# Where the results of two sparse experts layers are reordered: scattered by the layer, or gathered by the next attention

## What was changed

With `scattered` false, which both layers now use, a slot's result is stored by SyncE as one plain transfer into `slot_results`, in slot order. No result is scattered, read back or added in the experts block, and no norm is made there. The next `narrow_project` gets a `Fetch`: its GpSimd program gathers the results of a batch by 8 indirect transfers, with the slot positions `pos_i` as indices, 128 rows of 512 bytes each; VectorE adds them before it normalises the batch. There are two buffers for the batches. In GpSimd's program the gather of batch b + 1 stands ahead of the low parts of batch b. In layer 3's attention the low parts are made by VectorE instead (`low_parts`). The first loads of queries and keys for the attention itself stand after the last batch instead of after batch 2. The buffers `sy` now lie in the memory of `xnT_all`, and the memory of the read-back is taken in the projections' scope.

```diff
@@ -787,7 +793,7 @@
-    early = net.normed
+    early = 0
 
     with nc.Block() as block:
...
@@ -817,15 +824,25 @@
                     dve.tensor_tensor(full[:, b % 2, i], turned[:, 0, :], turned[:, 1, :], ALU.add).then_inc(sem(f"{name}_full"), 1)
                     dve.wait_ge(sem(f"{name}_full"), b + 1)
 
-            lead = early + 1 if early else 2
-            for b in range(early, lead):
+            def low_parts(b):
+                for i, (name, hi, lo) in enumerate(sides):
+                    at = slice(b * S, (b + 1) * S)
+                    dve.wait_ge(sem(f"{name}_high"), b + 1)
+                    dve.tensor_tensor(lo[:, at], full[:, b % slots, i], hi[:, at].bitcast(F32), ALU.subtract).then_inc(sem(f"{name}_parts"), 1)
+
+            lead = 2
+            for b in range(lead):
                 norm(b)
             for b in range(B):
                 if page:
                     rotate(b)
-                if lead + b < B:
-                    norm(lead + b)
-            dve.wait_ge(sem("xn_ready"), B - early)
+                elif not fetch.scattered:
+                    low_parts(b)
+                if b + lead < B:
+                    norm(b + lead)
+            dve.wait_ge(sem("xn_ready"), B)
+            if not page and not fetch.scattered:
+                dve.wait_ge(sem("k_parts"), B)
 
         @block.gpsimd
         def _(pool):
...
@@ -833,12 +850,16 @@
             pool.memset(k.v[:], 0.0).then_inc(sem("zeroed"), 1)
             pool.wait_ge(sem("zeroed"), 1)
             pool.memset(k.v[:, :, :, :, HD:HD + 1], 1.0).then_inc(sem("zeroed"), 1)
+            if not fetch.scattered:
+                fetch.gather(pool, 0)
             for b in range(B):
+                if not fetch.scattered and b + 1 < B:
+                    fetch.gather(pool, b + 1)
                 at = slice(b * S, (b + 1) * S)
-                for i, (name, hi, lo) in enumerate(sides):
+                for i, (name, hi, lo) in enumerate(sides if page or fetch.scattered else ()):
                     pool.wait_ge(sem(f"{name}_high"), b + 1)
                     nc.gpsimd.tensor_tensor(lo[:, at], full[:, b % slots, i], hi[:, at].bitcast(F32), ALU.subtract).then_inc(sem(f"{name}_parts"), 1)
-                if b == 2:
+                if b == (2 if fetch.scattered else B - 1):
                     pool.wait_ge(net.stacked_sem[0], net.stacked[0] + 16 * 6)
                     for m in range(2):
                         load_queries(net, pool, k, m)
...
@@ -847,6 +868,8 @@
         @block.sync
         def _(sp):
+            if fetch.scattered:
+                fetch.load(sp)
             for b in range(B):
 
                 sp.wait_ge(net.stacked_sem[b], net.stacked[b])
...
@@ -3035,8 +3058,58 @@
         self.xT = sb("xT", [P, XTS, P])
         self.t, self.a = sb("st", [P, 2, wide]), sb("sa", [P, 2, wide])
         self.h, self.hT = sb("sh", [P, HS, wide]), sb("shT", [P, HS, wide])
-        self.y = sb("sy", [P, YS, P])
-        self.back = sb("back", [P, B, 2, QT, P])
+        self.y = net.xnT_all[:, 0:YS * P].rearrange("p (s d) -> p s d", d=P)
+
+
+class Fetch:
+
+
+    def __init__(self, net, sb, scattered):
+        self.net, self.scattered = net, scattered
+        self.back = sb("back", [P, 2, 2, QT, P])
+        self.pairs_at = net.results[PAIRS:PAIRS + PICKED * P].rearrange("(i t b p) d -> b p i t d", i=2, b=B, p=P)
+        self.counts = list(net.back if scattered else net.picked)
+        self.sems = net.back_sem if scattered else net.picked_sem
+        self.landed = 16 * 2 if scattered else 16 * 2 * QT
+        for b in range(B):
+            if scattered:
+                net.back[b] += self.landed
+            else:
+                net.picked[b] += self.landed
+
+    def load(self, sp):
+        net = self.net
+        for i in range(YS):
+            sp.wait_ge(net.result_sem[i], net.result[i])
+        for b in range(B):
+            if b >= 2:
+                sp.wait_ge(net.sem("x_added"), b - 1)
+            for i in range(2):
+                sp.dma_start(self.back[:, b % 2, i], self.pairs_at[b][:, i]).then_inc(self.sems[b], 16)
+
+    def gather(self, pool, b):
+        net = self.net
+        if b == 0:
+            for i in range(YS):
+                pool.wait_ge(net.stored_sem[i], net.slot_stored[i])
+        if b >= 2:
+            pool.wait_ge(net.sem("x_added"), b - 1)
+        for i in range(2):
+            for t in range(QT):
+                j = B * QT * i + B * t + b
+                pool.indirect_dma_start(self.back[:, b % 2, i, t, :], None, net.slot_results, bass.IndirectOffsetOnAxis(net.pos_i[:, j:j + 1], 0)).then_inc(self.sems[b], 16)
+
+    def add(self, dve, ch, b):
+        net = self.net
+        x = x_of(net, b)
+        dve.wait_ge(self.sems[b], self.counts[b] + self.landed)
+        for i in range(2):
+            for t in range(QT):
+                last = dve.scalar_tensor_tensor(x[:, t, :], self.back[:, b % 2, i, t, :], net.scale[:, i, B * t + b:B * t + b + 1], x[:, t, :], ALU.mult, ALU.add)
+            if i == 0:
+                ch.link(last)
+        last.then_inc(net.sem("x_added"), 1)
+        dve.wait_ge(net.sem("x_added"), b + 1)
 
 
 def vector_slots(net, dve, ch, k, count_bank, rank_bank, index_bank):
...
@@ -3134,7 +3206,9 @@
     def kept(s):
 
-        return net.result[s % YS] + 16 * (s // YS + 1)
+        return (net.result if scattered else net.slot_stored)[s % YS] + 16 * (s // YS + 1)
+
+    kept_sem = net.result_sem if scattered else net.stored_sem
 
     with nc.Block() as block:
...
@@ -3146,18 +3220,10 @@
                 if b >= early:
                     sp.wait_ge(sem("xn_ready"), b - early + 1)
                 sp.dma_start(rows_at[b], n.xn[:, b * QT:(b + 1) * QT, :]).then_inc(net.rows_sem, 16)
-            for s in range(FULL_SLOTS - YS, FULL_SLOTS):
-                sp.wait_ge(net.result_sem[s % YS], kept(s))
-            for b in range(B):
-                for i in range(2):
-                    sp.dma_start(k.back[:, b, i], pairs_at[b][:, i]).then_inc(net.back_sem[b], 16)
-            if store is None:
-                return
-            out, done = store
-            for b in range(B):
-                sp.wait_ge(sem("x_added"), b + 1)
-                sp.dma_start(out[:, b * QT:(b + 1) * QT, :], x_of(net, b)).then_inc(done, 16)
-            sp.wait_ge(done, 16 * B)
+            if not scattered:
+                for s in range(FULL_SLOTS):
+                    sp.wait_ge(sem("y_taken"), s + 1)
+                    sp.dma_start(net.slot_results[s * P:(s + 1) * P, :], k.y[:, s % YS, :]).then_inc(net.stored_sem[s % YS], 16)
 
         @block.gpsimd
         def _(pool):
...
@@ -3169,7 +3235,7 @@
                         pool.wait_ge(sem("xT_done"), B + s - XGS + 1)
                     pool.indirect_dma_start(k.xg[:, s % XGS, :], None, net.rows, bass.IndirectOffsetOnAxis(k.index[:, s:s + 1], 0)).then_inc(net.gathered_sem[s % XGS], 16)
-                if s >= BEHIND:
+                if s >= BEHIND and scattered:
                     o = s - BEHIND
                     if o == 0:
                         pool.wait_ge(sem("pairs_ready"), 1)
...
@@ -3199,19 +3265,8 @@
                 dve.wait_ge(sem("y_done"), s + 1)
                 if s >= YS:
 
-                    dve.wait_ge(net.result_sem[s % YS], kept(s - YS))
+                    dve.wait_ge(kept_sem[s % YS], kept(s - YS))
                 dve.tensor_copy(k.y[:, s % YS, :], y_bank[:, 0:P]).then_inc(sem("y_taken"), 1)
-
-            def add_back(b):
-                x = x_of(net, b)
-                dve.wait_ge(net.back_sem[b], net.back[b] + 16 * 2)
-                for i in range(2):
-                    for t in range(QT):
-                        last = dve.scalar_tensor_tensor(x[:, t, :], k.back[:, b, i, t, :], r.scale[:, i, B * t + b:B * t + b + 1], x[:, t, :], ALU.mult, ALU.add)
-                    if i == 0:
-                        ch.link(last)
-                last.then_inc(sem("x_added"), 1)
-                dve.wait_ge(sem("x_added"), b + 1)
 
             vector_layernorm(dve, ch, net.x, n.xn, n, sem("xn_ready"), early)
             for b in range(B):
...
@@ -3229,14 +3284,6 @@
                     ch.link(dve.tensor_tensor(net.x[:], net.x[:], n.xn[:], ALU.add))
             for s in range(FULL_SLOTS - 2, FULL_SLOTS):
                 take_result(s)
-            for b in range(B):
-                add_back(b)
-                if b < ahead:
-                    for i in range(DOUBLE_PIECES if relu else PIECES):
-                        if relu:
-                            vector_double_piece(dve, ch, net, b * QT, (b + 1) * QT, i)
-                        else:
-                            vector_norm_piece(dve, ch, net.x, n, b * QT, (b + 1) * QT, i)
 
         @block.scalar
         def _(act):
```

(37 more changed lines are left out.)

## The program it belongs to

```python
# layer 0 (silu, hidden 512); layer 2 is alike, with relu(x @ wg) * (x @ wp), hidden 256, on x normalised, and returns x + expert_out
probs = softmax(x @ router_w.T); topk_p, topk_i = top_k(probs, 2)
h = silu(x @ gate_w[e].T) * (x @ up_w[e].T)
out += (topk_i == e).any(-1) * (h @ down_w[e].T) * mean_w        # summed over the experts e
x = x + out
# layer 1's attention: layer norm, q = xn @ wq, lat = xn @ w_down, k = lat @ wk_up, v = lat @ wv_up, rotary turn of q and k
# layer 3's attention: layer norm with gamma and beta after the shared one, q, k, v = split(xn @ w_qkv)
```

## The kernel as it stood

| | us |
|---|---|
| median of 3 runs (lowest, highest) | 2283.3 (2282.4, 2293.4) |
| profiled execution, its own time | 2285.0 |
| its span in the trace | 2283.2 |
| busy in it: PE, DVE, ACT, POOL | 1838.5, 1515.5, 1001.8, 633.2 |

### One profiled run, no edit

How to read it: one execution, slowest core, us unless ns; L and a number is a source line. 1 busy time by engine, 2 the same in 40 slices (tenths; PEclk the granted TensorE clock), 3 DMA queues, 4 the chain that set the end, 5 groups by cost and what they waited for, 6 DMA issues and landing times. The chain is left out here.

```text
span 2283.2 us, 33681 instructions
## 1 busy us (share of the span) xinstructions
PE 1838.5 (81%) x10612; PEld 1128.0 (49%) x10612; DVE 1515.5 (66%) x4126; ACT 1001.8 (44%) x2347; POOL 633.2 (28%) x968
## 2 busy tenths in 40 slices
PE   7598599489978976677768993763999889999898
PEld 3354466255544553333334552432333367877788
DVE  5666644756756767799986655327789665666655
ACT  3255143146644534455532441332477634444343
POOL 0242264111124300588853320762011010000110
PEclk8699699668988987799986995896699889999999
DMA  9321111331223200000023211123211000000000
GB/s 360 92 66 37 45 42 34 92 103 47 57 57 87 51 1 1 0 0 1 0 73 95 52 30 30 46 77 128 82 47 47 32 25 1 2 1 1 1 1 20
DMA packets 78349, 112.20 MB, mean 49 GB/s; under 512 B 14304, under 2 KB 48672, under 8 KB 77024
## 3 DMA queue, kind: packets, MB, share of 16 engines
q1 hardware_dynamic: 42608, 62.82, 8.4%
q0 software_dynamic: 34944, 46.68, 8.2%
q10 hardware_dynamic: 624, 0.54, 0.1%
HBM read 76.05 MB, written 38.49 MB: 50 GB/s over the span
## 5 line engine op out<-in xcount | busy, mean ns | idle before, releaser
L1044 DVE TENSOR_REDUCE m<-banks 128x1 f32<-128x512 f32 (+3 forms) x512 | 272.5, 584 | 92.7 <-PE banks L1208 53.9
L1176 ACT ACTIVATE p<-banks 128x512 f32<-128x512 f32 (+3 forms) x512 | 233.9, 523 | 97.4 <-PE banks L1254 53.1
L1484 DVE TENSOR_REDUCE m<-banks 128x2 f32<-128x308 f32 x384 | 166.6, 475 | 127.4 <-PE banks L1808 72.0
L1206 PE MATMUL banks<-K,Qf 32*128 32x512 f32 (+2 forms) x512 | 180.9, 513 | 14.3 <-PEq L366 9.3
L3746 PE MATMUL banks<-hc,w_start 128*128 128x512 f32 x256 | 126.6, 617 | 45.6 <-POOL hc L3682 45.6
L1252 PE MATMUL banks<-Q,K 32*128 32x512 f32 (+2 forms) x512 | 151.2, 490 | 14.7 <-ACT p L1176 12.9
L1752 ACT ACTIVATE p<-banks 128x512 f32<-128x512 f32 x240 | 132.4, 598 | 61.6 <-PE banks L1859 41.0
L3682 POOL TENSOR_TENSOR hc<-sh,cb 128x1024 f32<-128x1024 f32 x64 | 153.1, 2392 | 18.5 <-ACT cb L3705 9.4
L452 PE MATMUL banks<-w_start,xn 128*128 128x128 f32 x192 | 44.8, 389 | 138.5 <-PEq L366 45.9
L3649 DVE TENSOR_TENSOR_SCAN sh<-banks,dbx 128x512 f32<-128x512 f32 x128 | 149.5, 1210 | 2.1
L2162 ACT ACTIVATE p<-banks,negm 128x154 f32<-128x154 f32 x256 | 95.9, 389 | 119.1 <-DVE negm L2055 119.1
(11 more groups left out here) (477 smaller groups left out, 4486.3 us busy)
## 6 DMA issues: line engine op xcount, KB each, us to landing
Qf<-stack_q_plain POOLq DMA_DIRECT2D x48, 256.0 KB, 3.0
Qf<-stack_q_masked POOLq DMA_DIRECT2D x32, 256.0 KB, 3.0
K<-stack_k_self POOLq DMA_DIRECT2D x32, 256.0 KB, 3.1
w_ffn<-ffn_dram SPq DMA_DIRECT2D x1, 6144.0 KB, 35.6
stack_q_plain<-q_hi SPq DMA_DIRECT2D x24, 256.0 KB, 3.0
stack_q_masked<-q_hi SPq DMA_DIRECT2D x16, 256.0 KB, 2.9
back<-results SPq DMA_DIRECT2D x16, 256.0 KB, 4.9
stack_k_self<-k_hi SPq DMA_DIRECT2D x16, 256.0 KB, 3.6
```

What stands on the lines that cost most here:

```text
L1044: ins = dve.reduce_max(k.m[:, t, h:h + 1], bank[:, 0:(t + 1) * P if k.kind == "page" else S], AX)
L1176: nc.scalar.activation(k.p[:, x % PBUFS, q0:S], score_banks[x % 3][:, q0:S], ACT.Exp).then_inc(sem("exp_done"), 1)
L1206: last = pe.matmul(bank[:, 0:width], k.Qf[rows, n % k.nq, t * P:(t + 1) * P], k.K[rows, n % k.nks, 0:width], start=True, stop=True)
L1484: dve.reduce_max(k.m[:, t:t + 2, h], first_banks[c % 3][:].rearrange("p (a k) -> p a k", a=2)[:, :, 0:S2], AX).then_inc(sem("max_done"), 1)
```

## Measured

Run time went up by 0.83%.

The changed kernel takes 2307.4 us (median of 12 runs, 2296.9 to 2313.6) against 2286.7 us (12 runs, 2275.5 to 2297.1) of the kernel before. The ratio is 1.0083, with a 95% interval of 1.006 to 1.0105, so it is slower by some 19 us. Its profiled execution took 2301.8 us, with a span of 2299.9 us.

The account below looks back on a forecast made before the run. It took TensorE to bound layer 0's loop, GpSimd's issue layer 2's, and a cycle of waits layer 1's projections: 2283 - 14 (layer 2) + 3 (layer 3) + 31 (layer 1) = 2303 us, with 2289 to 2314 holding it 8 times in 10.

Parts of the forecast that it names:

- Scatters leave layer 0's slot loop without gain, as TensorE bounds it: Layer 0's slot loop: TensorE is busy 127 of 133 us, so taking the scatters from GpSimd gains nothing.
- Layer 2's loop, -14 us: Layer 2's slot loop: bound by GpSimd's issue at 2.55 us per slot; with gathers alone, about 100 falls to 86 us.
- where TensorE doesn't wait, a slot takes about 2.0 us: Layer 2's slot loop: TensorE sets the pace at about 2.0 us per slot, as gathers alone need 1.26 us.
- My 86 us: Layer 2's slot loop: predicted length of 39 slots after the change, from about 100 us before.
- Layer 3's projections, +1 and up to 2 for the weight load: Layer 3's projections: VectorE sets the pace, last low part at about 66 us, +1; weight load beside gathers may add 2.
- The ring in layer 1, 25 to 26 us a turn, +30 up to the last low part: Layer 1's projections: gather, norm, rotation and low parts wait in a cycle, paid for batches 2 and 3; +30 us.
- 4.1 us for the rotation and 2 for the parts: Layer 1's projections: the share of one 25 to 26 us turn that follows addition and norm.
- The loads of queries behind the last batch, +1 to 2: Layer 1, behind the last low part: the loads of queries add 1 to 2 us.
- Nothing elsewhere: All stages outside layer 2's slot loop and the projections of layers 1 and 3: the sum has no term for them.
- The strongest way to the other side: Gathers cost GpSimd about half their slot-loop cost: layer 1 loses 10, layer 2 gains 20, 2272 us; no chance of its own.

## Review

### Why the prediction was right in its total and wrong in its terms

The forecast was 2303 us, slower by 20; measured were 2307.4 us, slower by 19 (by the ratio) to 21 (by the medians). **The main cause is the order of GpSimd's program in the projections of layer 1.** There a gather stands behind the low parts of an earlier batch, these wait for high parts behind the rotation, the rotation waits for VectorE, and VectorE first waits for the gather. That stage grew from 66.8 to 118.6 us. With the 32 gathers put ahead of the low parts and nothing else changed, the stage fell to 90.3 us and the kernel to 2279.0 us, a ratio of 0.9941 (0.9918 to 0.9965) to the kernel before, which took 2289.2 us beside it: the sign of the whole change hangs on that order. The total was met because two mis-sized terms and one that I didn't have cancelled, and that is luck.

- **Scatters leave layer 0's slot loop without gain, as TensorE bounds it.** Right: from the start to its last result it took 396.0 us before and 397.6 after.
- **Layer 2's loop, -14 us. The mechanism was right, the size wrong.** With GpSimd rid of the scatters the loop fell from 99.8 to 74.4 us, and it was back at 99.8 us with the scatters put back. The step that failed is "where TensorE doesn't wait, a slot takes about 2.0 us". I took this from one slot between two waits of TensorE. The slot's true pace is 1.65 us, and it stood in the trace of the kernel before, in slots where the gathers were ahead (results at 1450.59, 1452.22, 1453.94 us). My 86 us were 39 slots of 2.0 us and 8 us that I didn't name; measured are 39 of 1.65 us, which is 64.4, and 10.0 for the rest, about what passes from the first gather to the first result (9.9).
- **Layer 3's projections, +1 and up to 2 for the weight load.** Right: 66.3 to 69.7 us.
- **The ring in layer 1, 25 to 26 us a turn, +30 up to the last low part. The mechanism was right, the size wrong.** The last low part came 110.5 us after the last result and not 94, which is +46. A turn is 30.9 us. The gather with its landing (11.3 us) and addition with norm (7.2) were about as priced. The step that failed is what follows the norm, 4.1 us for the rotation and 2 for the parts; it took 12.4. I had left out that ScalarE makes the high part only after the copies of values and latent, which wait for TensorE, and that TensorE, idle for 20 us in each turn, works at its lower clock: the matmuls between the norm and the high part took 8.4 us where the same ones took 4.4 at the upper level before. These 4 us of clock are the larger part of the 6.3 missing from a turn. Two turns are 11 of the 16 us by which the last low part was late; the other 5.7 are spread ahead of the first turn and behind the second, 48.7 us where the forecast left 43.
- **The loads of queries behind the last batch, +1 to 2.** Too small: from the last low part to the first copy of values in the attention 2.2 us became 8.1, and with the loads after batch 2 and layer 0 scattered it was 1.5.
- **Nothing elsewhere.** Wrong by some 13 us: the three touched stages lost 29.8 us, the profiled execution 16.8. The difference lies behind layer 3's projections, where two profiles of the kernel before took 686.5 us each and two of the changed kernel 673.2 and 674.7. At the start of layer 3's cross-attention VectorE no longer runs into GpSimd's memsets and addition, which is 5.1 us. The other 7 to 8 us go with a higher granted clock, 0.94 instead of 0.92 over this part. Whether a TensorE that idles more in the projections gets that clock later, or something else gives it, stays open; with the gathers put ahead the part took 681.4 us, at 0.92.

The strongest way to the other side, gathers at half their price (2273 us by its own sum, and not 2272), did not occur: a gather cost GpSimd 0.96 + 0.30 us in the slot loop of layer 2 before and 0.94 + 0.30 in the projections after.

The stage without the ring is still 23.5 us longer than before. With layer 0 scattered again and read back in the projections, where the additions and norms stay, it takes 76.0 us, 9.2 more than before. About 6 of these come with a block that ends 7.2 us after its last scatter. The other 14.3 us are, as read from the timelines and not tried alone, 6.8 for the late loads and some 7 for the gathers: the 8 of a batch take GpSimd 10 us, where the plain read-back of all batches took SyncE 5.4 us to issue in the kernel before.

### What to carry to other kernels

When transfers are moved into a stage as instructions of one engine, write down what stands ahead of each in that engine's program and follow it back to the transfer before: a short cycle through four engines costs its full length per turn and shows up as no engine busy. Put the issue of transfers as far ahead as the buffers allow, since the waits for free buffers already keep it safe. Take the pace of a loop that another engine holds up from a stretch of slots where it doesn't, and not from one slot between two waits; and compare a change's own stages before its total, for here 30 us of loss looked like 20.

### What the runs showed of the hardware

- GpSimd held VectorE up for whole instructions: in the kernel before, a 160-element operation of VectorE took 2.48 us instead of 0.30, beside GpSimd's memsets, and the next up to 4.64 instead of 0.32, until GpSimd's addition of 2048 elements ended. GpSimd's addition took 4.51 us in both kernels. The Trainium skill, page "SBUF — State Buffer", section "Who interferes with whom", says that a VectorE instruction with two SBUF inputs contends with a GpSimd instruction that reads SBUF; the 4.64 us agree. GpSimd's first operation of the block began 0.12 us ahead of the first of these VectorE operations in the slow case and 0.17 us behind it in the fast one, so a shift of 0.3 us at a barrier goes with 5.1 us.
- A block whose last instruction on GpSimd was an indirect store to HBM ended 7.2 us after that instruction in layer 0, and after layer 2 SyncE went on 7.3 us after it (1604.8 - 1597.5), though such a store lands 2.2 us after its issue in the median. Where SyncE stored the results in plain transfers the next block began 1.3 us after the last result (398.9 - 397.6). What the end waits for wasn't tried.
- Beside the load of layer 3's wide weights nearly all of the indirect gathers cost GpSimd the same 1.25 us each, and the first batch's additions began 11.2 us after its first gather, as in layer 1 (11.3). Queued behind that load in SyncE's queue, a plain read-back had its first additions some 7 us later.
